# GpSimd's rests of gate and up weights: one instruction of 512 columns, or two of 256 with a semaphore each

**Trace summary.** One profiled execution on the slowest core, in us unless ns is written; L12 is line 12 of the kernel. 1 busy time (PEld: TensorE's weight loads), 2 busy tenths in 40 slices (PEclk: granted clock), 3 DMA queues, 4 the chain that ended last, 5 costly groups with the idle time before them and its releaser, 6 DMA issues.

```text
span 1062.1 us, 18037 instructions
## 1 busy us (share of the span) xinstructions
PE 973.1 (92%) x6408; PEld 740.9 (70%) x6408; DVE 725.3 (68%) x1635; ACT 583.6 (55%) x1129; POOL 411.6 (39%) x536
## 2 busy tenths in 40 slices
PE   3799889899999999799999887899999999999998
PEld 2556547787888888565664785556555588888887
DVE  6567775758888658688986779777665366545444
ACT  3688865454545554156667552465556645545553
POOL 6525413345425445514213234532210244445442
PEclk9899989999999999989999998999999999999999
DMA  6956905465540567934621657662411434555553
GB/s 180 264 96 149 192 12 172 129 183 152 163 131 7 146 168 189 205 86 103 144 38 53 139 147 139 95 140 73 94 35 48 108 120 136 162 156 175 151 158 105
DMA packets 82067, 136.54 MB, mean 129 GB/s; under 512 B 11565, under 2 KB 40518, under 8 KB 79546
## 3 DMA queue, kind: packets, MB, share of 16 engines
q1 hardware_dynamic: 71034, 101.93, 32.8%
q0 software_dynamic: 10944, 33.45, 18.4%
HBM read 113.41 MB, written 22.97 MB: 128 GB/s over the span
## 4 chain that ended last, share of the span: by engine, by line
PE 70%; DVE 15%; ACT 5%; issue 3%; DMA 3%; POOL 3%; SPq 0%; DVEq 0%; ACTq 0%; POOLq 0%
PE psum L651 44%; PE psum L958 8%; PE psum L918 6%; PE psum L932 5%; ACT probs L1104 2%; DVE nmx L1422 1%; DVE nmx L1419 1%; PE psum L877 1%; DVE nmx L1420 1%; PE psum L759 1%; DMA weights_out<-combine 1%; DVE probs L1513 1%; DVE ff_hl L2089 1%; DMA queries<-queries_out 1%; DMA ff_w<-weights_out 1%
## 5 line engine op out<-in xcount | busy, mean ns | idle before, releaser
L1106 ACT ACTIVATE probs<-psum 128x512 f32<-128x512 f32 x256 | 144.4, 597 | 79.7 <-PE psum L918 76.0
L651 PE MATMUL psum<-ff_xh,ff_wh 128*128 128x512 f32 x424 | 170.7, 403 | 5.2 <-POOL ff_wl L2025 4.4
L918 PE MATMUL psum<-queries,keys 128*128 128x512 f32 x384 | 156.8, 439 | 11.5 <-ACT probs L1104 6.5
L651 PE MATMUL psum<-ff_xh,ff_wl 128*128 128x512 f32 x392 | 154.0, 393 | 0.0
L2025 POOL TENSOR_TENSOR ff_wl<-ff_raw,ff_wh 128x512 fp32r<-128x512 f32 x89 | 115.1, 1293 | 94.7 <-ACT ff_wh L1954 94.7
L651 PE MATMUL psum<-ff_wh,ff_hh 128*128 128x256 f32 x456 | 128.6, 286 | 9.7 <-DVE ff_hl L2089 9.6
L651 PE MATMUL psum<-ff_wh,ff_hl 128*128 128x256 f32 x456 | 128.3, 285 | 0.0
L932 PE MATMUL psum<-keys,queries 128*128 128x512 f32 x256 | 114.4, 463 | 15.1 <-DVE nmx L1420 5.5
L2074 DVE TENSOR_TENSOR psum<-ff_s,psum 128x512 f32<-128x512 f32 x98 | 68.2, 696 | 82.8 <-PE psum L651 81.6
L2030 POOL TENSOR_TENSOR ff_wl<-ff_raw,ff_wh 128x256 fp32r<-128x256 f32 x89 | 66.9, 752 | 123.3 <-ACT ff_wh L1962 123.2
L958 PE MATMUL psum<-probs,values 128*32 128x256 f32 x1664 | 111.7, 391 | 3.2 <-DVE probs L1513 3.0
(11 more groups left out here) (276 smaller groups left out, 2165.0 us busy)
## 6 DMA issues: line engine op xcount, KB each, us to landing
ff_w<-weights_out SPq DMA_DIRECT2D x94, 256.0 KB
ff_raw<-in_ff SPq DMA_DIRECT2D x89, 256.0 KB, 4.1
ff_raw<-in_ff SPq DMA_DIRECT2D x102, 128.0 KB, 2.1
keys_out<-keys_turned SPq DMA_DIRECT2D x24, 512.0 KB, 3.8
keys<-keys_out POOLq DMA_DIRECT2D x48, 256.0 KB, 5.1
queries_out<-queries_turned SPq DMA_DIRECT2D x24, 256.0 KB, 3.4
keys<-keys_out POOLq DMA_DIRECT2D x48, 128.0 KB, 5.4
queries<-queries_out POOLq DMA_DIRECT2D x32, 192.0 KB, 6.0
```

The costliest lines, as they stand in the source:

```text
L651: last = eng.matmul(dst, lhs[i](k), rhs[j](k), start=start and n == 0, stop=stop and n == groups * len(pairs) - 1, skip_group_check=True)
L918: then(eng.matmul(dst, kst[buf(c)][:, pair, kt * P:(kt + 1) * P], qst[buf(c)][:, :, pair, :], start=True, stop=True, skip_group_check=True ...
L1106: ins = eng.activation(dst, src, ACT.Exp, scale=SCALE)
```

**Timings so far.**

- median of 3 runs: 1067.2 us (1065.48 to 1068.96)
- profiled execution: 1064.06 us, span 1062.1 us
- granted TensorE clock, mean: 0.977 of full speed
- TensorE matmul busy: 973.1 us, 92% of the span
- VectorE, ScalarE, GpSimd busy: 725.3, 583.6, 411.6 us (68%, 55%, 39%)
- chain that ended last: TensorE 70%, VectorE 15%, ScalarE 5%, DMA 3%, GpSimd 3%
- feed-forward matmuls (line 651) on that chain: 44%

**Reference program.**

```python
def _L1_ffn_ref(x, router_w, shared_gate, shared_up, shared_down, w_gate, w_up, w_down):
    shared = jax.nn.silu(xf @ shared_gate) * (xf @ shared_up) @ shared_down
    probs = jax.nn.softmax(xf @ router_w, axis=-1)
    topk_vals, topk_ids = jax.lax.top_k(probs, TOP_K)
    combine = jnp.zeros((N, E), dtype=xf.dtype).at[jnp.arange(N)[:, None], topk_ids].add(topk_vals)
    gated = jax.nn.silu(jnp.einsum('nd,edf->enf', xf, w_gate))
    up = jnp.einsum('nd,edf->enf', xf, w_up)
    y = jnp.einsum('enf,efd->end', gated * up, w_down)
    routed = jnp.einsum('ne,end->nd', combine, y)
    return (shared + routed).reshape(Bx, Tx, Dx)
```

**Patch.** The one GpSimd instruction over the 512 columns of gate and up becomes two, gate's 256 columns first (`f_w1r`), then up's 256 (`f_w1u`, a new semaphore). Gate's matmuls wait for the first as before, up's matmuls have a wait of their own for the second. What waited for the end of the whole (SyncE's load into the raw buffer, VectorE's first product) now waits for the second.

```diff
--- before.py
+++ after.py
@@ -612,7 +612,7 @@
         "st_full p_exp p_done mx_full mx_done o_full o_done neg_done on_done pw_in pw_out").split()
     FF_EVENTS = (
         "f_xn f_xt f_hi f_lo f_rt f_cb f_ct f_cth f_pin f_pout f_gf f_sd f_sw f_uf f_hm f_hh "
-        "f_hr f_dd f_w1h f_w1r f_w2h f_w2r f_acc f_gh f_gl f_re f_ree").split()
+        "f_hr f_dd f_w1h f_w1r f_w1u f_w2h f_w2r f_acc f_gh f_gl f_re f_ree").split()
     MEMORY_EVENTS = ("c_xn c_xt c_hi c_lo c_cnh c_cnl c_sf c_mx c_pn c_tf c_th c_tl c_pv c_x c_pin c_pout "
                      "c_mr q_int q_t q_tc q_diag q_sp q_sc").split()
     LOADS = ([f"d_x{b}" for b in range(B)] + [f"d_ct{b}" for b in range(B)] + [f"d_w0{m}" for m in range(4)] +
@@ -1619,7 +1619,7 @@
             return 0
         if kind in ("d_fw0", "d_fw1", "d_fw2"):
             return len(range(int(kind[4]), n, WEIGHTS))
-        return {"f_sd": n, "f_uf": n, "f_sw": n, "f_w1r": n, "f_w2r": n, "f_rt": 2, "f_re": 2,
+        return {"f_sd": n, "f_uf": n, "f_sw": n, "f_w1r": n, "f_w1u": n, "f_w2r": n, "f_rt": 2, "f_re": 2,
                 "f_ree": 2, "f_cb": 2, "f_ct": 2, "f_cth": 2, "f_gh": 1, "f_gl": 1}[kind]
 
     def ff_before(f, kind):
@@ -1850,6 +1850,7 @@
 
             def up(n, slot, h):
                 w(eng, "f_hr", n - 1)
+                w(eng, "f_w1u", n + 1)
                 lhs = [columns(wh, n, BU), columns(wl_up, n, BU)]
                 xh, xl = ff["xh"][h], ff["xl"][h]
                 then(passes(eng, psum[:, UP_BANKS[slot], :], lhs, [lambda c: xh[:, c, :], lambda c: xl[:, c, :]]), "f_uf")
@@ -2022,8 +2023,9 @@
         def pool(eng, heads=None, lead=None, extra=None):
             def lo_up(n, slot):
                 w(eng, "f_w1h", n + 1)
-                then(eng.tensor_tensor(wl_up(n, 0, 2 * D), raw(n)[:, 0:2 * D],
-                                       wh(n, 0, 2 * D).bitcast(F32), ALU.subtract), "f_w1r")
+                for c0, kind in ((BG, "f_w1r"), (BU, "f_w1u")):
+                    then(eng.tensor_tensor(wl_up(n, c0, c0 + D), raw(n)[:, c0:c0 + D],
+                                           wh(n, c0, c0 + D).bitcast(F32), ALU.subtract), kind)
 
             def lo_down(n, slot):
                 w(eng, "f_w2h", n + 1)
@@ -2065,7 +2067,7 @@
                 eng.wait_ge(sems[f"d_fw{s}"], (n // WEIGHTS + (ff_before(f, f"d_fw{s}") + 1)) * 16)
                 w(eng, "f_sd", n + 1)
                 if n < 2:
-                    w(eng, ("f_w1r", "f_w2r")[n], 3)
+                    w(eng, ("f_w1u", "f_w2r")[n], 3)
                 then(eng.tensor_tensor(ff_s[:, slot, :], psum[:, GATE_BANKS[slot], :], ff_w[s][:, :], ALU.mult), "f_sw")
 
             def gated(n, slot):
@@ -2140,7 +2142,7 @@
 
         def load_tile(eng, n):
             slot = n % RAWS
-            for name, free, (c0, c1) in zip("ud", ("f_w1h", "f_w2h") if sign else ("f_w1r", "f_w2r"), pieces):
+            for name, free, (c0, c1) in zip("ud", ("f_w1h", "f_w2h") if sign else ("f_w1u", "f_w2r"), pieces):
                 if n >= FIRST + RAWS:
                     w(eng, free, n - RAWS + 1)
                 elif n >= FIRST:
```

**Predicted.** TensorE was taken to bound the feed-forward stages. A gain of 2.1 us at its waits for GpSimd's rests less 0.5 us lost at part starts gave -1.6 us from 1067.2: 1065.6 us, range 1062.2 to 1068.8.

**After the run.** The kernel needs nearly the same time, 0.29% less.

The kernel went from 1066.09 us (median of 20 runs) to 1062.72 us (20 runs, 1059.55 to 1068.02): ratio 0.9971, 95% interval 0.9957 to 0.9984, that is 3.1 us less (1.7 to 4.6). The ratio is estimated from all runs and is not the quotient of the two medians, which would give 3.4 us. The time lies inside the forecast range, near its lower end and at the edge of what was called no change, and the gain is about twice the forecast 1.6 us.

What follows compares the result with a forecast made beforehand.

Steps and rivals of the forecast that it cites:

- what was called no change: Whole kernel: a time within 0.3% of the kernel before, given a chance of 0.68.
- The price of the halves: GpSimd's rests: 512 columns take 1293 ns, 256 take 752; gate's half ready 0.54 us earlier, up's 0.21 us later.
- No gain in the steady loop: Steady feed-forward loop, 4.2 us of matmuls a tile: gate's rests come earlier than needed, so the change does nothing.
- the rival: TensorE's queue: added GpSimd instructions and up's second wait cost 40 to 50 ns a tile, giving 1070.5 us; slower 0.12.
- The loss at the start of a part: First feed-forward part: two split instructions delay VectorE 0.42 us, about 0.4 us reaching TensorE; last part perhaps 0.1 us.
- the two smaller waits: Two of TensorE's five waits for GpSimd's rests, placed in the second feed-forward part; may give 0.5 us more.
- the 0.5 us that was hoped for: Possible extra gain at two waits placed in the second feed-forward part, partly eaten by VectorE's own chain.
- the gain of 2.1 us: TensorE's waits for GpSimd's rests: three at 0.54 us give 1.6 us, two others perhaps 0.5 us.

**Why the prediction was right in direction and half the size.**

**Main cause.** In the steady loop of the feed-forward parts TensorE's matmuls follow each other without a pause, but at five places of the kernel before a gate product waited for GpSimd to make the rests of its weights, 4.4 us together. The split lets gate start after 256 columns and not after 512. At the three of them on the chain that ended last, the time from the start of the rests to gate's first matmul fell from 1.27, 1.29 and 1.34 us to 0.74, 0.75 and 0.79 us. That the early start is what counts, and not the two shorter instructions, is shown by one run: with both instructions kept but gate waiting for both of them, these times rose to 1.47 to 1.52 us and the kernel took 2.1 us more than before (0.3 to 4.0 more), where the change itself took 3.1 us less (1.7 to 4.6 less) and, timed again, 2.7 us less.

**The price of the halves: right for the first, a little large for both.** It was taken as 0.75 us for 256 columns against 1.29 us for 512, so 0.54 us earlier and 0.21 us later. Measured: 742 ns each, 0.55 us earlier, and 0.15 us later for both, because two in a row overlap by 0.05 us in the trace and take 1.44 us. The two sizes give (1293 - 752) / 256 = 2.1 ns a column, an estimate from this trace. The Trainium skill, "GPSIMD Engine Reference", section "Elementwise — side-by-side cycle accounting", has about 2.6 cycles per element for a tensor_tensor; at the 1.2 GHz in its specifications that is an estimate of 2.2 ns, and the trace agrees.

**No gain in the steady loop: right, from a wrong reading.** It was taken that the rests are ready 0.55 us before gate needs them. That was misread: the rests end at 967.92 us, but the matmul at 968.47 us is not the first of the gate that uses them. It is the first of up of the tile before, and that gate follows (timeline of TensorE, kernel before):

```profile
968.35 0.28 PE L651 MATMUL psum<-ff_wh,ff_hl 128*128 128x256 f32 x1
...
969.85 0.40 PE L651 MATMUL psum<-ff_xh,ff_wh 128*128 128x512 f32 x1
...
971.24 0.28 PE L651 MATMUL psum<-ff_wh,ff_hh 128*128 128x256 f32 x1
...
972.67 0.40 PE L651 MATMUL psum<-ff_xh,ff_wh 128*128 128x512 f32 x1
```

The twelve matmuls between one down and the next are six of up (from 968.47) and six of the next tile's gate (from 969.85). So the rests were ready 1.9 us before gate needed them, and up, from 972.67, starts 2.8 us behind gate. There is nothing to gain here, and the measured times say the same: in the last part 552 matmuls in a row took 96.89 us before and 96.88 us after.

**No loss in TensorE's queue: the rival was wrong.** The strongest way to a slower kernel was that the second wait ahead of each up costs 40 to 50 ns a tile, 4.9 us in all. The same pair of numbers excludes it: those 552 matmuls are 23 tiles, which at 40 to 50 ns each would have taken 0.9 to 1.2 us more, and the extra wait in front of each of their up products added nothing.

**The loss at the start of a part: right in place for two parts, one missed.** VectorE's first product waits until GpSimd has made the rests of three tiles; two split instructions stand in that queue. Forecast 0.4 us in the first feed-forward part and 0.1 us in the last, found 0.28 and 0.13 us. The first was too large because each pair costs 0.15 us and not 0.21. With the rests of the first three tiles of each part left whole, the first part's start is back at 1.53 us from the third gate to the first down, from 1.81. The forecast put the second part's start at nothing, and it costs 0.22 or 0.23 us in each of the four kernels that split its first tiles and nothing in the four that don't. It comes from VectorE's work on the routing weights: an operation that takes 0.2 us in the kernel before takes 0.67 us behind the shifted GpSimd instructions, while an earlier one falls from 0.82 to 0.58 us, together 0.23 us more.

**Where the waits lie: wrong.** The forecast put the two smaller waits into the second feed-forward part. They are in the second half of the first: it has 28 steps of 4.2 us from 162 us on and ends near 300 us, and the waits were at 238 and 243 us. Nor did they give the 0.5 us that was hoped for: 0.66 and 0.36 us before, 0.10 and 1.26 us after in the profiled pair. With only the second part split, the waits of 1.59 and 0.91 us at 251 and 281 us were unshortened, and the kernel took 1.3 us less with an interval that holds zero (3.0 less to 0.3 more); with the other two split it took 2.3 us less (0.9 to 3.8).

**The size: too small, and not fully explained.** The sum was -2.1 + 0.5 = -1.6 us; the measured interval of the change goes from -1.7 to -4.6, that of its repetition from -1.0 to -4.3. The term that is off is the gain of 2.1 us, read from the waits of one execution. What the traces can add to it is one small side effect that the forecast had left out. At about 193 us VectorE's scaling of attention outputs runs beside GpSimd's rests, on the chain. Chain of the kernel before, and then of the changed one (start us, us, what):

```profile
192.83 1.77 DVE o_n L1492 x2
```

```profile
192.65 1.65 DVE o_n L1492 x2
```

In the three kernels with the first part unsplit this pair takes 1.77 us, in the five with it split 1.64 or 1.65 us, the one with the joint wait included. Before, the first of the two took 1.53 us and ended 0.15 us after GpSimd's instruction of 512 columns; after, they took 0.99 and 0.83 us, each ending 0.15 us after a half. TensorE's idle time behind that VectorE chain is 2.92 us in the former and 2.74 or 2.75 us in the latter: 0.17 us gained. The Trainium skill, "SBUF — State Buffer", section "SBUF: two separate sides", says that VectorE and GpSimd share a pair of ports as an exclusive lock, held for a whole instruction, which VectorE's two-port modes and, against a GpSimd operation that reads SBUF, its operations with two SBUF inputs need. The trace agrees so far as these operations of VectorE end right behind one of GpSimd; no run here isolates the ports.

So single places, counted from the start of the rests, account for 1.6 + 0.17 - 0.28 - 0.22 - 0.13 = 1.1 us. In the profiled pair TensorE itself won less at the three waits, 0.7 us and not 1.6, because at two of them the rests started later than before. The times say 3.1 and 2.7 us, with intervals that come down to 1.7 and 1.0 us. What the difference is stays open. It isn't the clock: the changed kernel timed again and the kernel before had the same mean granted clock, 0.974. It seems to hang on the early release, since the kernel that differs from the changed one by gate's wait alone took 4.8 us more by the two ratios (0.9975 and 1.0020), where the three places give 3 x 0.73 = 2.2 us; but that kernel had six runs, and no interval was taken of this difference.

One candidate is only argued: the number and length of the waits change with when the weights land. The traces do show how much hangs on it. Of the three places, only the wait at 279 us does not lie behind a landing, and it is steady: 0.91 to 0.94 us in the two traces with one instruction that wait there, 0.40 or 0.41 us in the four with two and the early release, 1.13 us in the one with two and the joint wait. The one at 249 us is not. From the 48 matmuls of the first part that start near 210 us to this gate TensorE took 37.38 and 37.95 us in two kernels that are alike in this part, unsplit. In the four with the early release it took 37.08, 37.49, 38.05 and 39.77 us, in the order of the landing on the chain, which came 7.10, 7.39, 8.08 and 8.63 us after its issue. The gate behind the last part's landing waited 0.72 us before, 0.39 us in one execution of the changed kernel and 0.10 us in another. One trace is one draw of them. With gate freed of its wait for the rests (its product then lacks them) the kernel took 3.5 us less (1.7 to 5.5), so a gain of 2 to 3 us for cutting each wait by 0.55 us is possible but not derived.

**What to carry to other kernels.**

When one instruction makes the operands of two products, give each product its own half and its own signal if the engine that makes them has room: the steady loop gains nothing, and a place where the consumer starts dry can gain the half's time. Count the places where the consumer does wait, multiply by the time of the half, and subtract the fixed cost of the added instruction wherever a queue of them runs without a pause, as at the start of a stage. Such a sum gave the direction here and half the size. A gain of some tenths of a per cent needs many timed runs. A trace shows a place that compute alone decides to some 0.03 us; at a place behind a DMA landing, one execution can differ from the next by more than the change. Attribute a wait to its stage by counting steps, not by the look of the time line, and look at every start of a stage, not only at the first.

**What the runs showed of the hardware.**

TensorE's clock goes with a part of the scatter that is of the size of the change. After the idle time of 2.7 to 2.9 us that ends at about 200 us, the granted clock drops to its lower level in seven of the eight traces. The kernel before and the changed one, TensorE by stretch (start:end, us, busy and count, granted clock, DMA share, GB/s):

```profile
200.00:204.00 4.00, 3.52 (x15) 0.58 0.15 55
```

```profile
200.00:204.00 4.00, 3.86 (x27) 1.00 0.17 58
```

A clock of 1.00 is 2.4 GHz; 0.58 is a mean over a stretch mostly at 1.2 GHz. The same 18 matmuls took 4.44 us before (200.48 to 204.92) and 2.90 us after (200.14 to 203.04). This isn't the change's work: in the second profile of the changed kernel the stretch from 200 to 204 us is at 0.69 and the 18 matmuls took 4.4 us again, after 2.74 us of idle time, where the first had 1.00 after 2.75. With gate freed of its wait, the drop came only some 0.7 us after TensorE had started again. The Trainium skill, "TensorE: Matmul & The Clock Gate", section "Part 1: The HAM clock gate (the "warmup" mystery)", says that the activity monitor's window runs free of the kernel; equal idle times with unequal outcomes agree with that. Over the 20 runs of the changed kernel, time and mean granted clock (0.968 to 0.982) are correlated at -0.68, and the times spread over 8.5 us. That is a correlation and doesn't say how much of the spread the clock makes.

A GpSimd instruction of 256 columns costs 57% of one of 512 (742 against 1293 ns), so about 0.19 us of each is fixed. Two in a row took 1.44 us, 0.15 us more than the one.
